# Throwaway matmuls on TensorE before and inside the first two mLSTM batches

### Which function is being tuned?

```python
x = x + tanh(g_xattn[0]) * mlstm(layernorm(x), ctx, ctx, Wi, bi, Wf, bf, ln_scale)
x = x + tanh(g_ffn[0])   * ffn(layernorm(x), W1, W2)
x = x + tanh(g_xattn[1]) * gqa(layernorm(x), ctx, Wq, Wk, Wv, Wo, ...)
x = x + tanh(g_ffn[1])   * experts(x, router, gate, up, down)
# mlstm: gates = [q, k, v] @ [Wi, Wf] + b;  log D from cumulated log_sigmoid(f) and i
#        C = (q k^T / sqrt(dh)) * exp(log D - max);  h = C / norm @ v;  norm over each head
```

### What was edited?

A helper `keep_warm` issues n matmuls of the identity with the first 512 columns of the constants, into a bank whose content nobody reads. It is called in five places: 5 ahead of the first transposes, 4 behind the last transposes, 12 ahead of the transposes of the second block, 4 ahead of the first decay, and 3 behind each score pair of the first batch and of the first three units of the second. The context gates move from behind the third batch's transposes to behind the last. The loads of `sel` and `ctx` are now issued once ctxT has landed.

```diff
+def keep_warm(pe, bank, const, n):
+    for _ in range(n):
+        pe.matmul(bank, const[:, C_IDENT:C_IDENT + P], const[:, 0:512], start=True, stop=True)
...
@@ first_layernorm
+        spare_ps = m.ps("l0_spare", 1)
...
             def _(pe):
+                spare_bank = spare_ps[:, 0, :]
                 pe.wait_ge(*const_ready)
+                keep_warm(pe, spare_bank, const, 5)
                 for b in range(B):
                     pe.wait_ge(ln_done, TPB * b + TPB)
...
                     last.then_inc(turned, 1)
-                    if b == B - 2:
-                        gates_of_ctx(pe)
+                keep_warm(pe, spare_bank, const, 4)
+                gates_of_ctx(pe)
                 pe.wait_ge(stored, B)
                 gates_of_x(pe)
@@ mlstm_rows
             def _(pe):
+                pe.wait_ge(gates_done, 1)
+                keep_warm(pe, cps[:, 0, :], const, 12)
                 pe.wait_ge(ex_done, 1)
@@ mlstm_and_ffn
                 def decay(b, u):
                     blk, hh = divmod(u, HH)
+                    if b == 0 and u == 0:
+                        keep_warm(pe, fps[:, 1, :], const, 4)
                     if u == 0:
                         pe.wait_ge(g_ready, 2 * b + 2)
...
                     last.then_inc(scores_done, 1)
+                    if b == 0 or (b == 1 and u < UNITS - 1):
+                        keep_warm(pe, fps[:, 1, :], const, 3)
@@ flamingo
             def loads_beside_norm(sp):
+                sp.wait_ge(ctxT_in, 16)
                 sp.dma_start(sel[:, :], t["sel"]).then_inc(sel_in, 16)
```

### What does the profiler show before the change?

How to read it: one execution, slowest core, us unless ns; L and a number is a source line. 1 busy time by engine, 2 the same in 40 slices (tenths; PEclk the granted TensorE clock), 3 DMA queues, 4 the chain that set the end, 5 groups by cost and what they waited for, 6 DMA issues and landing times. The chain is left out here.

```text
span 818.4 us, 10982 instructions
## 1 busy us (share of the span) xinstructions
PE 725.0 (89%) x3696; PEld 546.7 (67%) x3696; DVE 540.2 (66%) x1256; ACT 362.9 (44%) x734; POOL 299.3 (37%) x438
## 2 busy tenths in 40 slices
PE   3499999997567899999999998999998999679996
PEld 2287877776443578775787775778766888536664
DVE  5535476764458788886988867889859887413332
ACT  1312132323215676664766665666656566311110
POOL 1012443344247343471454633445615443201111
PEclk9555699999789999999999999999999999879999
DMA  7720000000039970000000000000011035060000
GB/s 202 275 85 1 1 0 2 1 1 0 1 118 338 324 275 1 1 2 14 0 15 13 1 2 14 1 14 14 1 61 43 14 133 191 13 207 17 11 19 9
DMA packets 22454, 49.77 MB, mean 61 GB/s; under 512 B 3152, under 2 KB 13778, under 8 KB 21728
## 3 DMA queue, kind: packets, MB, share of 16 engines
q1 hardware_dynamic: 20320, 45.60, 16.8%
q0 software_dynamic: 1360, 3.21, 1.1%
q10 hardware_dynamic: 720, 0.27, 0.2%
HBM read 45.87 MB, written 20.88 MB: 82 GB/s over the span
## 5 line engine op out<-in xcount | busy, mean ns | idle before, releaser
L1077 POOL TENSOR_SCALAR c_probs<-c_probs,c_inv 128x512 f32<-128x512 f32 x128 | 88.6, 692 | 231.7 <-DVE c_inv L1240 231.0
L1129 ACT ACTIVATE c_probs<-c_sps,c_bias,c_scale 128x512 f32<-128x512 f32 x128 | 99.5, 777 | 113.2 <-DVE c_bias L1235 112.4
L1228 DVE TENSOR_REDUCE c_nmax<-c_sps 128x1 f32<-128x512 f32 x128 | 87.8, 686 | 43.7 <-PE c_sps L1423 42.6
L1447 PE MATMUL c_ops<-c_PTh,c_Vh 128*128 128x256 f32 x256 | 90.5, 354 | 3.1 <-DVE c_PTl L1245 1.5
L1363 PE MATMUL c_pps<-later,c_kvT 128*128 128x512 f32 x180 | 87.7, 611 | 5.9 <-DMA c_kvT<-in_ctxT 3.6
L1245 DVE TENSOR_TENSOR c_PTl<-c_tps,c_PTh 128x512 fp32r<-128x512 f32 x128 | 87.5, 683 | 7.1 <-ACT c_PTh L1134 7.1
L1432 PE MATMUL c_tps<-const,c_probs 128*128 128x128 f32 x512 | 76.8, 272 | 0.0
L1134 ACT ACTIVATE c_PTh<-c_tps 128x512 fp32r<-128x512 f32 x128 | 75.5, 590 | 2.9 <-PE c_tps L1432 2.6
L1460 PE MATMUL c_wps<-wo,c_attnT 128*128 128x256 f32 x256 | 75.4, 380 | 0.0
L1423 PE MATMUL c_sps<-c_KTh,c_qTh 128*128 128x512 f32 x128 | 68.6, 536 | 6.3 <-DVE c_qTl L1252 3.5
L1447 PE MATMUL c_ops<-c_PTh,c_Vl 128*128 128x256 f32 x256 | 72.1, 282 | 0.0
(11 more groups left out here) (247 smaller groups left out, 1535.7 us busy)
## 6 DMA issues: line engine op xcount, KB each, us to landing
sorted_x<-in_empty SPq DMA_DIRECT2D x1, 16416.0 KB, 54.0
shared<-in_gate SPq DMA_DIRECT2D x8, 512.0 KB, 54.3
later<-in_up SPq DMA_DIRECT2D x8, 512.0 KB, 4.2
last<-in_down SPq DMA_DIRECT2D x8, 512.0 KB, 8.2
g_xs<-sorted_x SPq DMA_DIRECT2D x15, 256.5 KB, 3.7
later<-in_wqT SPq DMA_DIRECT2D x1, 2048.0 KB, 9.0
wo<-in_woT SPq DMA_DIRECT2D x1, 2048.0 KB, 14.2
X<-in_x SPq DMA_DIRECT2D x2, 512.0 KB, 5.8
```

What stands on the lines that cost most here:

```text
L1077: pool.tensor_scalar(probs[:, i % 3, :], probs[:, i % 3, :], inv[:, i:i + 1], 1.0, ALU.mult, ALU.mult).then_inc(normed, 1)
L1129: act.activation(probs[:, i % 3, :], sps[:, i % 2, :], ACT.Exp, bias=bias[:, i:i + 1], scale=scale[:, i:i + 1], accum_out=total[:, i:i + 1 ...
L1228: dve.tensor_reduce(nmax[:, i:i + 1], sps[:, i % 2, :], AX.X, ALU.max, negate=True).then_inc(max_done, 1)
L1447: last = pe.matmul(ops[:, 0, 0:2 * P], v[:, k, kv * HD:(kv + 1) * HD], pt[:, pair % 2, k, :, :].rearrange("p h s -> p (h s)"), start=(k == ...
```

### How fast was the old version?

| | |
|---|---|
| median of 3 runs | 820.18 us (817.78 to 821.61) |
| the profiled execution | 820.14 us, span 818.4 us |
| mean granted TensorE clock | 0.926 |
| TensorE matmul busy | 725.0 us, 89% of the span |
| VectorE busy | 540.2 us, 66% |
| ScalarE busy | 362.9 us, 44% |
| GpSimd busy | 299.3 us, 37% |

### What did the forecast say?

The prediction took TensorE to set the pace ahead of the attention, its first batch at 1.2 GHz. A later start and two shorter batches, +5.8 - 7 - 1, sum to about -2 us: 818 us, range 811 to 824.

### What happened to the run time?

Change in run time: +0.81%.

The changed kernel takes 826.11 us in the median of six runs (824.59 to 827.74), the kernel before 819.11 us beside it: a ratio of 1.0081, 95% interval 1.0046 to 1.0115. It is slower by about 7 us, outside the predicted range and on the other side. Executions of one kernel differ by up to 2.5% here, so the ratios with their intervals decide, which leave out the executions more than 1.5% above the fastest of their kernel, while medians and ranges of times hold all of them. A trace stands for one execution alone (the one of the change: span 826.0 us, 7.6 us over that of the kernel before).

The account below looks back on a forecast made before the run.

Parts of the forecast that it names:

- The start of the first decay: Ahead of the first batch: throwaways delay transposes to about 18, gates to 24.7, first decay to near 40.3 us, 5.8 later.
- The size of a throwaway: On TensorE: one of 512 columns takes about 0.87 us at 2.4 GHz, twice that at 1.2, and lengthens the queue.
- The first batch, "about 31 us (7 saved)": First batch: real work about 20.5 us at 2.4 GHz, plus four times 2.6 us of throwaways; about 31 us, 7 saved.
- The second batch, "about 37 (1 saved)": Second batch: real work about 28.5 us at 2.4 GHz, plus three times 2.6 us of throwaways; about 37 us, 1 saved.
- Later batches and stages stay as they are.: Everything behind the second batch: no change in time expected.
- The way to the slower side that was named: Clock falls before the first decay; first batch stays at 1.2 GHz, throwaways cost double: about 832 us; slower given 0.19.

### Why was the prediction wrong?

The main cause of the slower time is the 25 throwaways (the matmuls of `keep_warm`) ahead of the first batch of the mLSTM, whose price the clock that they raise does not pay back. They stand in TensorE's stream, which works in order, and run past the waits that they should fill: with the moved gates and loads alone the first decay (the first matmul of the first batch) started at 30.63 us, with the throwaways ahead of it at 40.34. With these 25 left out and everything else kept, the kernel took 0.9986 of the time before (interval 0.9951 to 1.0021); with them, 1.0081 (1.0046 to 1.0115). Without any throwaways in the batches the same 25 took the kernel from 0.9948 to 1.0047. The prediction had priced the later start and expected 8 us back in the first two batches together; back came 0.9 in the traces (76.00 to 75.09 us), where the 21 throwaways in these batches add 24.5 us to TensorE's work and the clock falls all the same.

Point by point:

- **The start of the first decay.** The prediction had 40.3 us, 5.8 later than before; it is 40.34. The steps to it held as well: the transposes ended at 18.32 us (forecast 18), the gates at 24.48 (24.7), the twelve throwaways behind the gates at 35.38 (35). What it did not see is that the 5.8 us are the rest of two larger amounts. The new order of gates and loads alone takes 3.85 us off (30.63 against 34.48 us), and the throwaways cost 9.7 us. Of these, 5.45 lie ahead of the end of the gates (24.48 against 19.03 us) and 4.26 behind it: the twelve take 10.54 us, the four ahead of the first decay 3.67.
- **The size of a throwaway.** Forecast as about 0.87 us at 2.4 GHz; twelve took 10.54 us, 0.88 each. This held, and so did the claim that they lengthen the queue in the batches: in the first batch TensorE was busy for 32.36 of 32.36 us.
- **The first batch, "about 31 us (7 saved)".** It took 32.36, 5.66 saved. The clock fell to 0.50 (1.2 GHz) once inside it, at about 55 us, and the throwaways under it took 4.19 us instead of 2.84.
- **The second batch, "about 37 (1 saved)".** This is the step that failed. It took 42.73 us, 4.75 more than before, and 42.89 in a second trace. The prediction let the clock stay high: its 28.5 us of real work at 2.4 GHz and three times 2.6 us of throwaways make 36.3. The clock fell to 0.50 twice, at about 72 and 89 us, and the mean was 0.84 instead of 0.74 before. The three groups of throwaways then took 3.56, 2.68 and 4.51 us from their first start to the next real matmul, 10.75 together, and the clock returned 6.0 of them. This term makes 5.75 of the 9.8 us between the -2.2 that the forecast terms add up to and the 7.6 us by which the span grew.
- **"Later batches and stages stay as they are."** They came out 2.65 us longer by the traces (-2.13 in the third batch, +4.27 from the fourth to the attention, +0.51 behind it). The clock's dips lie differently there: its mean was 0.96 instead of 0.92 in the third batch, and 0.83 instead of 0.88 from the fourth to the attention. The rest, from the attention on, is the same in every trace within 1.2 us (578.7 to 579.9).
- **The way to the slower side that was named.** It had the clock fall ahead of the first decay, and the first batch stay at 1.2 GHz. That didn't happen: the first batch ran at 0.94. The slower time came with a clock that was raised. Nor does its 832 us follow from its terms: 38.0 us and four times 5.2 make a first batch of 58.8 us and a time of about 846.

What stays open: whether the second batch's throwaways cost anything by themselves, and so how much of its 4.75 us is theirs. One trace without them shows that batch at 37.88 us instead of 42.73, but over ten runs the kernel without them stood at 1.0094, with them at 1.0081. Its times without them scatter from 819.81 to 834.52 us, with them from 822.77 to 828.47; which pieces of the slower executions are longer was not traced. Nor is the kernel before's 37.98 us a firm mark: in three other kernels without throwaways in the second batch (the new order alone, with eight throwaways in the wait ahead, with the 25 ahead) that batch took 41.32, 41.29 and 40.87 us, and in the kernel with throwaways in the batches alone 39.15. The time of the 21 throwaways in the two batches is not clear of noise either: they took the kernel from 0.9948 to 0.9986 without the 25 and from 1.0047 to 1.0081 with them, and the intervals overlap both times.

The Trainium skill, page "TensorE: Matmul & The Clock Gate", section "What's actually happening", says of the clock that "the default state is throttled, and activity releases the throttle". The trace agrees on the release: the five throwaways ahead of the transposes start 0.85 us a record apart at first and 0.43 us apart from 14.69 us on. By the same section of the Trainium skill the array is at 1.2 GHz when it has been idle; this case's falls at 72 and 89 us come without: TensorE was busy for 2.00 of 2.00 us in each window of 2 us from 70 to 74 and from 88 to 92 us.

### What carries over to other kernels?

A matmul that exists to raise the clock takes its full time on the engine that sets the pace, here 0.88 us at the high clock and about twice that at the low one: put it only where the trace shows that TensorE waits, count how many fit (eight fitted a wait that twelve and four more overran), and set against it what the raised clock returns in the stretch behind. Before adding the returns, look in the trace at how long a raised clock lasts under the real work; here it fell some 2 us behind the first decay after eight throwaways, and some 9 us behind it after 25 with none in the batches. A change in several parts deserves a run of each part: the moved gates and loads alone took 0.9948 of the time before, and that gain was hidden under a slower sum.

### What did the runs show of the hardware that was not expected?

- A busy TensorE isn't a fast one. In the kernel before it was busy for 38.02 of 38.02 us of the first batch at a granted clock of 0.50 throughout. With the new order and only eight throwaways, in the wait ahead of the second block's transposes, it was busy for 58.00 of 58.00 us, from 34 to 92 us, at 0.50.
- The clock column was wrong ahead of the first change of level. In the changed kernel it reads 1.00 from 9 to 15 us, but the weight loads of the first throwaways, one a record, start 0.85 us apart there and 0.43 us apart a little later, the spacing of the low level and of the high one: they start 0.85 us apart again at a clock of 0.50 from 93.61 us on, and 0.43 apart at 1.00 from 24.91 us on (first the busy time of that window: its length, busy us of PE, PEld, DVE, ACT and POOL, the clock, then the DMA's share and rate; then the timeline of weight loads: start us, us):

```profile
9.00:15.00 6.00, 5.30 (x7) 2.35 (x8) 5.30 (x18) 0.00 (x0) 2.54 (x4) 1.00 0.54 180
```

```profile
11.57 0.33 PEld L119 LDWEIGHTS l_spare<-const 128*128 128x128 f32 x1 [0.52 <-issue]
12.43 0.33 PEld L119 LDWEIGHTS l_spare<-const 128*128 128x128 f32 x1 [0.52 <-issue]
...
15.12 0.19 PEld L119 LDWEIGHTS l_spare<-const 128*128 128x128 f32 x1 [0.24 <-issue]
...
15.55 0.19 PEld L119 LDWEIGHTS l_spare<-const 128*128 128x128 f32 x1 [0.24 <-issue]
```

- A higher mean clock went with a longer time. The changed kernel's executions of 824.59 to 827.74 us had a mean granted clock of 0.951 to 0.957, the traced one of the kernel before 0.926 in 820.14 us: the added matmuls take what the added clock gives.
